# Half-precision routed rows, folded biases and adding result transfers in a fused recurrent block and expert layer

## The chip, the cores and the metric

The kernel is one program on one core of a Trainium2 chip. The metric is device time in microseconds (us) of one execution. Three runs of the kernel before took 832.76, 836.9 and 838.97 us, median 836.9. Engines are called PE (TensorE), DVE (VectorE), ACT (ScalarE), POOL (GpSimd) and SP (SyncE, which here only starts transfers).

## The reference

There are 16 sequences of 256 tokens, 4096 tokens of width 256, and two layers, each wrapped as `x + layernorm(layer(layernorm(x)))`.

```
xp = x @ W_in.T ;  gates = xp @ W_gate.T + b_gate        # 4 heads of 64: i, f, o, c
i = exp(i); f = sigmoid(f); o = sigmoid(o); cd = tanh(c)
c = f*c + i*cd                                           # scan over the tokens
h = o * tanh(c * rsqrt(mean(c*c) + 1e-6) * rms_w)
y = h @ W_out.T

logits = x @ router_weight.T + router_bias               # 16 experts
top 4 of them, softmax over the 4 -> weights
gate, up = split(x @ gate_up_proj[e] + gate_up_proj_bias[e])
act = (clip(up, -7, 7) + 1) * min(gate, 7) * sigmoid(1.702 * min(gate, 7))
out = sum over the 4 experts of weight * (act @ down_proj[e] + down_proj_bias[e])
```

## The kernel before

**Stage 1, the recurrent layer and the routing.** The tokens are cut into 8 blocks (`NBLK`) of 512, a block into 4 subtiles of 128. `steps` (L311) is a software pipeline written out by hand: in step s each engine runs the gates of block s, the norm and output product of block s-1, and the second norm, the routing and the row transfers of block s-2. Inside a step the order on every engine is fixed; 8 gate products (`c` = 0 to 7, L465) pace PE, and ACT evacuates each of them (`gate_chunk`, L679 to L688, with a 128x1024 copy at L667 after the sixth). For block s-2 ACT writes the normalised row x2 with `norm_x1` (L702 to L706) straight into the row buffer, after a wait for `rows_free` (the row buffer's last transfers have landed). DVE chooses the experts (`choose`, L1071) and then does the statistics of block s-1 (`y_stats`, L1034, and `y_norm`, L1039), on which ACT's `norm_y` (L725, L728) waits; behind `norm_y`, ACT makes the input of the next step's gates (`evac_x`, L674). POOL's `scatter` (L884) then sends 16 indirect transfers (L889) for the block: each writes 128 rows of 288 f32 words (256 of x2, 16 expert weights, 16 result places) to the place in `routed` that belongs to an expert.

**Stage 2.** The expert weights are split into a high and a low f16 half (`high` on ACT, L745; `low` on DVE, L1176), beside the last row transfers.

**Stage 3, 144 tiles of 128 routed rows** in order of expert. SP loads a row tile (L415). PE transposes it (two f32 transposes, L585), multiplies a selector by `bias_gu` (L591) to put the expert's bias into the accumulator, then adds six f16 products for gate and up (L597 to L599), two f32 transposes of the activation and six products for down (L617 to L619). ACT and DVE evacuate the row into its two halves, bound gate and up and form the activation. POOL copies the weight and the place of each row out of the row tile (L912 to L917) and writes the 128 result rows with an indirect transfer (L904) to `expert_out`, one row for each of a token's four choices.

**Stage 4.** SP loads `expert_out` in 32 transfers of 512 KB (16.8 MB), POOL adds the choices pairwise (L928), DVE adds the two pairs (L1294), PE adds this to the weighted down biases (L648, L654), and DVE, ACT and DVE make the last norm and the residual; ACT sends the store (L848).

The order of the work in a step comes from these lines on DVE:

```
choose(s - 2, po)
...
y_stats(s - 1, ...)
```

Of the kernel before, what the change touches and what calls it, by code (L numbers as in the profile page):

```python
# [18 lines left out]
P = 128  # L19
# [17 lines left out]
UN = 6  # L37
TURNS = -(-TILES // UN)
TILES = TURNS * UN
HELD = 16  # L40
LIMIT, ALPHA = 7.0, 1.702
LN_EPS, RMS_EPS = 1e-5, 1e-6
MAGIC = float(0x5F3759DF)
ZIN = 8
# [8 lines left out]
PER_TURN = 96  # L53
# [3 lines left out]
C_TILE = C_SEL + 8 * P  # L57
C_TRI16 = C_TILE + TILES
C_PAD = C_TRI16 + E
C_DUMP = C_PAD + ROW  # L60
C_LEN = C_DUMP + UN

B_TRI, B_ONE, B_PICK = 0, 128, 256
B_LEN = B_PICK + E * P


def constants():
    c = np.zeros((P, C_LEN), np.float32)
    p = np.arange(P)
    c[:, C_IDENT:C_IDENT + P] = np.eye(P)  # L70
    c[:, C_HALF:C_HALF + 2] = (p[:, None] // HD) == np.arange(2)
    c[:, C_IOTA:C_IOTA + E] = np.arange(E)
    c[:, C_BASE:C_BASE + E] = np.arange(E) * REGION
    c[:, C_DEST:C_DEST + BT * TOPK] = (TOPK * (P * np.arange(BT)[None, :, None] + p[:, None, None])
                                       + np.arange(TOPK)).reshape(P, -1)
# [5 lines left out]
    c[:, C_TILE:C_TILE + TILES] = np.arange(TILES)  # L81
    c[:E, C_TRI16:C_TRI16 + E] = np.arange(E)[:, None] <= np.arange(E)
    c[:, C_PAD + DIM:C_PAD + DIM + E] = 2 * ZROWS
    c[:, C_DUMP:C_DUMP + UN] = ZROWS + P * np.arange(UN) + p[:, None]
    b = np.zeros((P, B_LEN), np.float32)
    b[:, B_TRI:B_TRI + P] = p[:, None] < p
    b[:, B_ONE:B_ONE + P] = 1.0
    for e in range(E):
        for part in range(3):
            b[32 * part + e, B_PICK + e * P:B_PICK + (e + 1) * P] = 1.0  # L90
    return c, b
# [32 lines left out]
def build(nc, x, w_in, w_gate, b_gate, rms_w, w_out, w_router, b_router, w_gu, b_gu, w_dn, b_dn,  # L124
# [9 lines left out]
    with ctx:  # L134
# [6 lines left out]
        routed = nc.dram_tensor("routed", [PAD0 + P, ROW], f32, kind="Internal").ap()  # L141
        expert_out = nc.dram_tensor("expert_out", [ZROWS + UN * P, DIM], f32, kind="Internal").ap()

# [7 lines left out]
        bias_gu = sb("bias_gu", [P, 2 * FF], bf16)  # L151
        Bdn = sb("Bdn", [E, DIM])
        tab_row = sb("tab_row", [1, TILES], i32)
        tab_e = sb("tab_e", [1, TILES], i32)
        tab_pad = sb("tab_pad", [1, E], i32)
# [5 lines left out]
        KBf = W[:, 0:B_LEN]  # L161
        ident = K[:, C_IDENT:C_IDENT + P]
# [4 lines left out]
        def cut(n, parts=P):  # L167
# [19 lines left out]
            for n, k in zip((0, 1, *range(PARTS + AHEAD - LATE, PARTS + AHEAD)), (PAIRS,) * 6 + (BT, KT))]  # L187

        bias_src = arena[:, stage - KT * BLK - BT * DIM:stage - KT * BLK - BT * DIM + 2 * FF]
        spread = [arena[:, stage - KT * BLK - BT * DIM + 2 * FF + n * P:  # L190
                        stage - KT * BLK - BT * DIM + 2 * FF + (n + 1) * P] for n in range(2)]
        bias_rest = arena[:, stage + 2 * PART:stage + 3 * PART]
        junk = cut(PART // 2).bitcast(bf16)
        rows = [cut(BT * ROW).rearrange("p (j d) -> p j d", j=BT) for _ in range(2)]

        at[0] = 0
        xg = [cut(ROW) for _ in range(UN)]
        xh, xl, ah, al = [[cut(DIM // 2).bitcast(f16).rearrange("p (k t) -> p k t", k=KT) for _ in range(2)]
                          for _ in range(4)]
        gate = [cut(FF) for _ in range(2)]  # L200
        up = [cut(FF) for _ in range(2)]
        sg = [cut(FF) for _ in range(2)]
        glu = [cut(FF) for _ in range(2)]
        act_ = [cut(FF) for _ in range(2)]
        yb = [cut(DIM) for _ in range(UN)]
        dst = [cut(1).bitcast(u32) for _ in range(UN)]
        dstf = [cut(1) for _ in range(UN)]
        wgt = [cut(1) for _ in range(UN)]
        wraw = [cut(1) for _ in range(UN)]

        zz = [cut(2 * DIM).rearrange("p (u d) -> p u d", u=2) for _ in range(2)]
        sT = [cut(BT * P, E) for _ in range(2)]
        ws = [cut(BT * E).rearrange("p (j e) -> p j e", j=BT) for _ in range(2)]
        yz = [cut(BT * DIM).rearrange("p (j d) -> p j d", j=BT) for _ in range(2)]
        zin = [W[:, n * PART:(n + 1) * PART].rearrange("p (k d) -> p k d", k=TOPK) for n in range(ZIN)]
        zs = [W[:, n * PART:(n + 1) * PART].rearrange("p (u k d) -> p u k d", u=2, k=2)
              for n in range(ZIN, ZIN + ZIN // 2)]

# [12 lines left out]
        bR = tiny(E)  # L231
# [16 lines left out]
        dest = tiny(BT * TOPK).rearrange("p (j s) -> p j s", s=TOPK)  # L248
# [9 lines left out]
        gu_hi, gu_lo = tiny(1), tiny(1)  # L258
        oh = sb("oh", [P, BT, TOPK, E])
        prod = sb("prod", [P, BT, TOPK, E])  # L260
        slot_e = sb("slot_e", [P, BT, E])
# [4 lines left out]
        rowf = xT[0:1, 1, 0:TILES]  # L266

# [6 lines left out]
        bias_zero, bias_in, bias_done = sem("bias_zero"), sem("bias_in"), sem("bias_done")  # L274
# [18 lines left out]
        xg_in = [sem(f"xg_in{u}") for u in range(UN)]  # L293
        tr_mm, xh_ready, xl_ready, gu_mm = sem("tr_mm"), sem("xh_ready"), sem("xl_ready"), sem("gu_mm")
        gate_ready, sg_ready, act_ready = sem("gate_ready"), sem("sg_ready"), sem("act_ready")
        aT_mm, ah_ready, al_ready, y2_mm = sem("aT_mm"), sem("ah_ready"), sem("al_ready"), sem("y2_mm")
        y2_ready = sem("y2_ready")
        dst_copied, dst_ready = sem("dst_copied"), sem("dst_ready")
        y_sent = [sem(f"y_sent{u}") for u in range(UN)]
        z_in = [sem(f"z_in{u}") for u in range(ZIN)]  # L300
        zs_ready = sem("zs_ready")
        zz_ready, zz_free = sem("zz_ready"), sem("zz_free")
        sT_mm, sT_ready = sem("sT_mm"), sem("sT_ready")
        rz_ready, yz_ready, yo_ready = sem("rz_ready"), sem("yz_ready"), sem("yo_ready")
        out_sent, ws_ready = sem("out_sent"), sem("ws_ready")
# [20 lines left out]
        def experts(eng, first, n):  # L326

            _, values = nc.values_load_multi_w_load_instructions(
                tab_e[0:1, ds(first, n)], engines=[eng], min_val=0, max_val=E - 1,
                skip_runtime_bounds_check_because="the table holds counts, capped at the last expert")  # L330
            return values

        def tiles(step, name=None):

            known = []
            for j in range(TILES + 3):
                if name and j + 2 >= len(known) and len(known) < TILES:
                    known += experts(name, len(known), min(HELD, TILES - len(known)))
                if name:
                    step(j, known[j] if j < TILES else None, known[j - 3] if j >= 3 else None)  # L340
# [17 lines left out]
        def _(sp):  # L358
# [3 lines left out]
            sp.sem_inc(zz_free, ZIN // 2)  # L362
            sp.sem_inc(y2_ready, 2)
            sp.sem_inc(yz_ready, 2)
# [10 lines left out]
            sp.dma_start(WrT, w_router).then_inc(s_w, 16)  # L375
            sp.dma_start(bG, b_gate).then_inc(s_w, 16)
            sp.dma_start(rmsw, rms_w).then_inc(s_w, 16)
            sp.dma_start(bR, b_router).then_inc(s_w, 16)
# [5 lines left out]
            sp.wait_ge(kb_ready, 1)  # L384

# [5 lines left out]
            for c in range(0, PARTS - LATE, 2):  # L391
                load_weights(c, c + 2, s_moe)
            sp.wait_ge(bias_zero, 1)
            for part in range(3):
                sp.dma_start(bias_src[32 * part:32 * part + E, :], b_gu).then_inc(bias_in, 16)
# [3 lines left out]
            sp.wait_ge(log_mm, NBLK)  # L399
            load_weights(PARTS - 2, PARTS, s_last)  # L400
# [3 lines left out]
            pad = K[:, C_PAD:C_PAD + ROW]  # L404
# [3 lines left out]
            sp.dma_start(routed[PAD0:PAD0 + P, :], pad).then_inc(pad_sent, 16)  # L408
            sp.wait_ge(pad_sent, 16 * (E + 1))
# [3 lines left out]
            def load_tile(j, u):  # L413
                r = sp.value_load(tab_row[0:1, j:j + 1], min_val=0, max_val=PAD0)
                sp.dma_start(xg[u], routed[ds(r, P), :]).then_inc(xg_in[u], 16)  # L415

            for j in range(TILES):
                if j >= UN:
                    sp.wait_ge(tr_mm, j + 1 - UN)
                    sp.wait_ge(dst_ready, j + 1 - UN)  # L420
                load_tile(j, j % UN)
# [4 lines left out]
            z_v = expert_out[0:ZROWS, :].rearrange("(n p k) d -> n p k d", p=P, k=TOPK)  # L426

            def load_z(n, u):
                sp.dma_start(zin[u], z_v[ds(n, 1), :, :, :].rearrange("n p k d -> (n p) k d")).then_inc(z_in[u], 16)

            for u in range(ZIN):
                load_z(u, u)
            with sp.Fori(1, NTILE // ZIN) as i:
                for u in range(ZIN):
                    sp.wait_ge(zs_ready, ZIN * i + (u + 1 - ZIN))
                    load_z(ZIN * i + u, u)
# [4 lines left out]
        def _(pe):  # L441
# [58 lines left out]
            def transposes_x2(t, rw):  # L500
                pe.wait_ge(x2_ready, t + 1)
                for k in range(KT):
                    for j in range(BT):
                        last = nc.tensor.transpose(PS[:, k, j * P:(j + 1) * P], rw[:, j, k * P:(k + 1) * P], ident)
                    last.then_inc(x2T_mm, 1)

            def logits(t, later):
                if later:
                    pe.wait_ge(slot_ready, t)
                pe.wait_ge(x2T_ready, 2 * t + 2)  # L510
# [23 lines left out]
            def step(s, s0, i=None):  # L534
                new, mid, old = on(s0, 0), on(s0, 1), on(s0, 2)
                for c in range(CHUNKS):
# [13 lines left out]
                    if c == 3 and old:  # L550
                        transposes_x2(s - 2, rows[s0 % 2])
# [8 lines left out]
            pe.wait_ge(s_w, 16 * 5)  # L560
# [18 lines left out]
            pe.wait_ge(bias_done, 1)  # L579
            pe.wait_ge(low_done, PARTS + AHEAD)  # L580

            def tile_transposes(j):
                pe.wait_ge(xg_in[j % UN], 16 * (j // UN + 1))
                for k in range(KT):
                    last = nc.tensor.transpose(PS[:, j % 2, k * P:(k + 1) * P],  # L585
                                               xg[j % UN][:, k * P:(k + 1) * P], ident)
                last.then_inc(tr_mm, 1)

            def gate_up(j, e):
                acc = PS[:, 2 + j % 2, :]  # L590
                mm(acc, KB[:, ds(e * P + B_PICK, P)], bias_gu[:, :], start=True, stop=False)  # L591
# [785 lines left out]
```

## Time and profile before

| | |
|---|---|
| runs | 832.76, 836.9, 838.97 us |
| profiled execution | 835.2 us: span 833.4, and 1.8 us around it |
| PE busy | 673.6 us (81%) |
| DVE busy | 668.7 us (80%) |
| POOL busy | 510.6 us (61%) |
| ACT busy | 421.3 us (51%) |
| transfers | 103.87 MB, mean 125 GB/s |

The shares are means over four stages with different limits, so the argument reads the profile stage by stage: a view of busy time in windows for the whole, and the timeline of one engine for the order in which work releases work. In a timeline row the columns are: start in us from the span's start, duration in us, engine and line, operation, output and input, count, and in square brackets the idle time ahead of it on its engine and what ended it. Rows of `xN` put N equal instructions together. The granted clock is the share of full speed that PE was given (1.00 is 2.4 GHz, 0.50 is 1.2 GHz).

### The profile page before, as it was taken

The numbers are of one execution on the slowest core, as the hardware profiler recorded it, in microseconds if no ns is written. First come the engines' busy times: TensorE is split into PE (matmuls) and PEld (weight loads), VectorE is DVE, ScalarE is ACT, GpSimd is POOL, SyncE is SP. The second block draws the span as 40 slices with busy tenths as digits, with TensorE's granted clock in tenths as the row PEclk, the third lists the DMA queues.
The fourth block names the chain that finished last, engine by engine and source line by source line (L and its number), as shares of the span: only waits on it lengthen the run. The fifth ranks groups of instructions, "written<-read, shape, count | busy, mean of one in ns | idle before, by whom it ended". The sixth has DMA issues, their size and how long they took to land.

```text
span 833.4 us, 15299 instructions
## 1 busy us (share of the span) xinstructions
PE 673.6 (81%) x3498; PEld 423.4 (51%) x3546; DVE 668.7 (80%) x1933; ACT 421.3 (51%) x933; POOL 510.6 (61%) x884
## 2 busy tenths in 40 slices
PE   5889998998977120399999999999999999956663
PEld 2355665566556120166666666666666666523331
DVE  4736777886876889399999999999999999928885
ACT  3436576786643556155555555555555555512222
POOL 0000035655474676378888888888888888875440
PEclk9959999999985655699999999999999999965655
DMA  8930012212121555323333343434343344279712
GB/s 309 370 152 0 1 51 79 99 71 85 71 91 63 183 179 173 99 88 105 106 103 107 109 109 105 111 97 113 103 109 108 110 108 108 81 288 361 238 40 101
DMA packets 52522, 103.87 MB, mean 125 GB/s; under 512 B 8608, under 2 KB 37424, under 8 KB 50656
## 3 DMA queue, kind: packets, MB, share of 16 engines
q1 hardware_dynamic: 35168, 61.05, 24.6%
q0 software_dynamic: 13056, 37.77, 12.0%
q10 hardware_dynamic: 4224, 4.19, 1.5%
q8 instruction: 31, 0.51, 0.3%
q14 instruction: 43, 0.35, 0.1%
HBM read 58.53 MB, written 44.45 MB: 124 GB/s over the span
## 4 chain that ended last, share of the span: by engine, by line
POOL 42%; issue 18%; PE 17%; DVE 12%; ACT 3%; DMA 3%; POOLq 2%; SPq 1%; DVEq 1%; ACTq 0%
POOL expert_out L904 18%; POOL routed L889 8%; POOL arena L912 6%; PE PS L465 5%; POOL arena L917 5%; PE PS L496 3%; POOL arena L913 2%; POOL arena L915 2%; DVE small L1003 2%; PE PS L654 2%; PE PS L488 2%; PE PS L473 2%; PE PS L648 1%; DMA routed<-arena,small 1%; PE PS L513 1%
## 5 line engine op out<-in xcount | busy, mean ns | idle before, releaser
L889 POOL DMA_INDIRECT routed<-arena,small x128 | 140.6, 1099 | 199.3 <-DVE small L1131 157.6
L667 ACT ACTIVATE arena<-PS 128x256 f16<-128x256 f32 (+2 forms) x172 | 71.2, 420 | 239.9 <-PE PS L585 171.4
L904 POOL DMA_INDIRECT expert_out<-arena x144 | 154.5, 1073 | 43.2 <-issue 31.0
L465 PE MATMUL PS<-arena 128*128 128x512 f32 x256 | 124.8, 629 | 7.6 <-ACT arena L667 7.6
L597 PE MATMUL PS<-W,arena 128*128 x288 | 109.7, 381 | 2.7 <-issue 0.2
L598 PE MATMUL PS<-W,arena 128*128 x288 | 109.5, 380 | 0.0
L599 PE MATMUL PS<-W,arena 128*128 x288 | 109.4, 380 | 0.0
L585 PE MATMUL PS<-K,arena 128*128 128x128 f32 x288 | 55.9, 276 | 39.0 <-DMA arena<-routed 36.2
L1280 DVE TENSOR_SCALAR arena<-PS,small 128x256 f32<-128x256 f32 x144 | 69.7, 484 | 16.7 <-PE PS L599 5.7
L465 PEld LDWEIGHTS PS<-arena 128*128 128x128 f32 x256 | 48.8, 201 | 61.2 <-issue 50.7
L617 PE MATMUL PS<-W,arena 128*128 x288 | 78.6, 273 | 0.6 <-issue 0.3
L618 PE MATMUL PS<-W,arena 128*128 x288 | 78.7, 273 | 0.0
L619 PE MATMUL PS<-W,arena 128*128 x288 | 78.5, 273 | 0.0
L1281 DVE TENSOR_SCALAR arena<-PS,small 128x256 f32<-128x256 f32 x144 | 77.0, 535 | 0.0
L585 PEld LDWEIGHTS PS<-K,arena 128*128 128x128 f32 x288 | 39.8, 142 | 69.7 <-DMA arena<-routed 37.4
L1287 DVE SCALAR_TENSOR_TENSOR arena<-arena,small 128x256 f32<-128x256 f32 x144 | 70.0, 486 | 5.1
L1265 DVE SCALAR_TENSOR_TENSOR arena<-PS,arena 128x256 f16<-128x256 f32 x144 | 59.7, 415 | 14.3 <-ACT arena L667 14.3
L1270 DVE SCALAR_TENSOR_TENSOR arena<-PS,small,arena 128x256 f16<-128x256 f32 x144 | 68.8, 478 | 0.6 <-ACT arena L667 0.6
L915 POOL TENSOR_SCALAR arena<-arena,small 128x1 f32<-128x1 f32 x144 | 59.8, 416 | 14.4
L667 ACT ACTIVATE arena<-PS,arena 128x256 f32<-128x256 f32 x144 | 67.2, 467 | 1.4 <-POOL arena L917 0.7
L667 ACT ACTIVATE arena<-PS,small 128x256 f16<-128x256 f32 x144 | 65.9, 458 | 0.8 <-PE PS L605 0.8
L831 ACT ACTIVATE arena<-arena 128x256 f32<-128x256 f32 x144 | 59.9, 416 | 3.3 <-DVE arena L1280 3.3
(160 smaller groups left out, 1389.3 us busy)
## 6 DMA issues: line engine op xcount, KB each, us to landing
arena<-routed SPq DMA_DIRECT2D x144, 144.0 KB
W<-expert_out SPq DMA_DIRECT2D x32, 512.0 KB, 6.9
W<-w_gu SPq DMA_DIRECT2D x8, 1024.0 KB, 14.5
X<-x SPq DMA_DIRECT2D x8, 512.0 KB, 5.6
W<-w_dn SPq DMA_DIRECT2D x4, 1024.0 KB, 7.1
out<-X ACTq DMA_DIRECT2D x8, 512.0 KB, 2.9
routed<-K SPq DMA_DIRECT2D x17, 144.0 KB, 1.8
expert_out<-arena POOLq DMA_INDIRECT x144
```

The lines of the kernel that those rows point to most:

```text
L465: last = mm(PS[:, 2 + c % 2, :], WcT[:, k, c * P:(c + 1) * P], xT[:, k, :], start=(k == 0), stop=(k == KT - 1))
L585: last = nc.tensor.transpose(PS[:, j % 2, k * P:(k + 1) * P], xg[j % UN][:, k * P:(k + 1) * P], ident)
L597: mm(acc, xh[j % 2][:, k, :], hi, start=False, stop=False)
L598: mm(acc, xh[j % 2][:, k, :], lo, start=False, stop=False)
L599: last = mm(acc, xl[j % 2][:, k, :], hi, start=False, stop=(k == KT - 1))
L617: mm(acc, ah[j % 2][:, k, :], hi, start=(k == 0), stop=False)
L618: mm(acc, ah[j % 2][:, k, :], lo, start=False, stop=False)
L619: last = mm(acc, al[j % 2][:, k, :], hi, start=False, stop=(k == KT - 1))
L667: return nc.scalar.activation(o, i, ACT.Copy, **kw)
L889: pool.indirect_dma_start(routed, bass.IndirectOffsetOnAxis(ap=idx, axis=0), rows[b][:, jk // TOPK, :], None).then_inc(rows_sent[b], 16)
L904: pool.indirect_dma_start(expert_out, bass.IndirectOffsetOnAxis(ap=dst[u], axis=0), yb[u], None).then_inc(y_sent[u], 16)
L1281: L.send(v.tensor_scalar(up[b], PS[:, 2 + b, FF:2 * FF], gu_hi, gu_lo, ALU.min, ALU.max))
```

## The change

The constants first: result buffers 8 and not 6, result weights and places (`meta`) in 16 buffers, three buffers for some tile tensors, one more tile of distance between the stages of a tile (`A_LAG` 3, `D_LAG` 4), two result sums (`SUMS` 2).

Folding the biases. Column 255 of x2 is set to 1.0 in place of its value; the weights of the other columns have the row of column 255 subtracted, since a normalised row sums to zero, and the row of column 255 then holds the bias. For the router this is done in SBUF. For gate and up it is done by transfers: 16 transfers that add a negated weight row from DRAM to all 128 partitions, after all of `w_gu` is loaded, then a transfer of the bias row. Two DRAM sums are filled with zeros ahead of the weight loads.

```
+            sp.wait_ge(zero_ready, 1)
+            for a in range(SUMS):
+                sp.dma_start(sums[a][0:TOKENS, :].rearrange("(n p) d -> p n d", p=P),
+                             zero.unsqueeze(1).to_broadcast([P, NTILE, DIM])).then_inc(zero_sent, 16)
...
+            pool.wait_ge(nrow_out, 16)
+            pool.wait_ge(s_moe, 16 * (1 + PARTS_GU // 2))
+            for e in range(E):
+                pool.dma_start(W[:, (e + AHEAD) * PART:(e + AHEAD + 1) * PART].rearrange("p (k x) -> p k x", k=KT),
+                               neg_mem[e:e + 1, :].unsqueeze(1).to_broadcast([P, KT, 2 * FF]),
+                               accum_op=ALU.add).then_inc(minus_done, 16)
...
+            sp.wait_ge(minus_done, 16 * E)
+            sp.wait_ge(bias_out, 16)
+            sp.dma_start(W[P - 1:P, AHEAD * PART:(AHEAD + PARTS_GU) * PART]
+                         .rearrange("o (e k x) -> o e k x", e=E, k=KT)[:, :, KT - 1, :],
+                         bias_mem.rearrange("(o e) x -> o e x", o=1)).then_inc(bias_in, 16)
```

The row halves. `norm_x1` writes x2 to its own buffer without the wait for `rows_free`. ACT then writes the high f16 half and DVE the low one, side by side in the row; both have a fixed place in the step.

```
 # ACT
+            def row_high(t, par):
+                act.wait_ge(x2_ready, t + 1)
+                act.wait_ge(rows_free, t + 1)
+                copy(rows16[par][:, :, 0:DIM], x2, scale=float(2 ** X_BITS)).then_inc(hi_ready, 1)
...
                     if c == 5 and old:
+                        if s0 == 2:
+                            act.wait_ge(zero_sent, 16 * SUMS)
+                            act.wait_ge(bias_in, 16)
+                        row_high(s - 2, s0 % 2)
                         weights_exp(s - 2)
...
-            def norm_y(t):
+            def norm_y(t, later):
                 act.wait_ge(r2_ready, t + 1)
+                if later:
+                    act.wait_ge(lo_ready, t)
 # DVE
+            def row_low(t, par):
+                dve.wait_ge(hi_ready, t + 1)
+                v.scalar_tensor_tensor(rows16[par][:, :, DIM:2 * DIM], x2, float(2 ** X_BITS),
+                                       rows16[par][:, :, 0:DIM], ALU.mult, ALU.subtract).then_inc(lo_ready, 1)
...
                     choose(s - 2, po)
+                    row_low(s - 2, po)
```

In the scatter the 16 transfers of a block go one behind the other; it now waits for `lo_ready` too.

The tile loop. SP loads the two halves (1 KB a row) and, as a second transfer, 8 bytes a row of weight and place. PE makes four f16 transposes into one PSUM buffer, which ACT evacuates in one 128x512 copy; the bias product is gone; tanh reads the accumulator; POOL only sends the adding transfer.

```
-                mm(acc, KB[:, ds(e * P + B_PICK, P)], bias_gu[:, :], start=True, stop=False)
...
+                for k in range(2 * KT):
+                    last = nc.tensor.transpose(xT16[:, k * P:(k + 1) * P], xrow[j % UN][:, k * P:(k + 1) * P], ident16[:, :])
...
+            def evac_row(j):
+                act.wait_ge(x_mm, j + 1)
+                if j >= NX:
+                    act.wait_ge(gu_mm, j + 1 - NX)
+                copy(xq[j % NX].rearrange("p k t -> p (k t)"), xT16).then_inc(xq_ready, 1)
...
+                if j >= SUMS:
+                    pool.wait_ge(y_sent[(j - SUMS) % UN], 16 * ((j - SUMS) // UN + 1))
+                pool.indirect_dma_start(sums[j % SUMS], bass.IndirectOffsetOnAxis(ap=dst[j % MU], axis=0),
+                                        yb[u], None, compute_op=ALU.add).then_inc(y_sent[u], 16)
```

The engine programs read their table of tiles 12 entries at a time (`HELD`), SP now two tables of them. DVE's loop keeps the bound of up, `(sg + 1) * gate`, the product and the low half of the activation.

Stage 4. SP loads 16 times 512 KB (8.4 MB), DVE adds the two sums of a group of 512 tokens in one 128x1024 instruction (`sum_two`), PE adds them through a scaled identity, and POOL has no part.

```
+            for g in range(2):
+                sum_two(g)
+            for g in range(NBLK):
+                dve.wait_ge(z_mm, g + 1)
+                if g >= 1:
+                    dve.wait_ge(yz_ready, g)
+                stats(lambda j: PS[:, 2 + 2 * (g % 3) + j // 2, (j % 2) * DIM:(j % 2 + 1) * DIM], mv2, LN_EPS)
+                list(y_norm(rz_ready))
+                if g + 2 < NBLK:
+                    sum_two(g + 2)
+                if g >= 1:
+                    add_z(g - 1)
```

## Rows read from the trace of the kernel before

**Rows 1.** Busy time in windows by stage: us, engines, granted clock, DMA share, GB/s.

```profile
70.00:285.00 215.00, 175.12 (x782) 115.23 (x780) 162.68 (x607) 135.26 (x236) 103.19 (x96) 0.90 0.21 75
...
343.00:735.00 392.00, 380.69 (x2412) 247.54 (x2460) 358.52 (x864) 210.65 (x580) 329.07 (x720) 0.99 0.38 104
735.00:833.00 98.00, 55.04 (x117) 25.87 (x116) 67.79 (x216) 19.89 (x44) 40.67 (x32) 0.57 0.58 214
```

**Rows 2.** Timeline of PE over one tile of stage 3.

```profile
504.04 0.38 PE L585 MATMUL PS<-K,arena 128*128 128x128 f32 x2
...
504.48 0.27 PE L617 MATMUL PS<-W,arena 128*128 x1
504.59 0.27 PE L618 MATMUL PS<-W,arena 128*128 x1
...
505.14 0.38 PE L591 MATMUL PS<-bias_gu,KB 128*128 128x512 bf16 x1
505.35 0.38 PE L597 MATMUL PS<-W,arena 128*128 x1
...
506.65 0.38 PE L585 MATMUL PS<-K,arena 128*128 128x128 f32 x2
```

**Rows 3.** Timeline of PE: first gate product of steps 4, 5 and 6.

```profile
126.45 3.70 PE L465 MATMUL PS<-arena 128*128 128x512 f32 x8 [0.98 <-ACT arena L667]
...
157.15 3.70 PE L465 MATMUL PS<-arena 128*128 128x512 f32 x8 [1.12 <-ACT arena L667]
...
184.64 3.70 PE L465 MATMUL PS<-arena 128*128 128x512 f32 x8 [1.10 <-ACT arena L667]
```

**Rows 4.** Timelines of DVE and ACT late in step 5.

```profile
177.45 1.43 DVE L1003 BATCH_NORM_STATS2 small<-PS 128x6 f32<-128x256 f32 x4 [0.70 <-PE PS L496]
...
179.09 0.69 ACT L688 ACTIVATE W<-PS,small 128x512 f32<-128x512 f32 x1 [1.38 <-PE PS L465]
179.81 1.06 ACT L667 ACTIVATE W<-W 128x1024 f32<-128x1024 f32 x1
182.17 1.93 ACT L728 ACTIVATE W<-PS,small 128x256 f32<-128x256 f32 x4 [0.62 <-DVE small L1058]
```

**Rows 5.** Timeline of DVE in stage 2: one low half of the weights.

```profile
304.47 1.28 DVE L1176 SCALAR_TENSOR_TENSOR W<-W,small 128x1024 f16<-128x1024 f32 x1
```

**Rows 6.** Waits by waiter and releaser: total us, count, longest.

```profile
ACT arena L706 <- POOLq L892: 6.9, 4, 2.2
```

**Rows 7.** PE in the first steps: a window (columns as rows 1) and timeline.

```profile
42.00:44.00 2.00, 0.80 (x4) 0.80 (x4) 1.69 (x11) 1.90 (x3) 0.00 (x0) 0.50 0.97 406
...
43.20 3.58 PE L473 MATMUL PS<-K,W 128*128 128x2 f32 x16 [3.71 <-ACT W L715]
46.64 6.31 PE L465 MATMUL PS<-arena 128*128 128x512 f32 x8
```

**Rows 8.** Early loads (timeline of SP, window) and ACT in step 2.

```profile
23.92 5.31 SPq L388 DMA_DIRECT2D W<-w_gu  x8
...
35.00:40.00 5.00, 3.71 (x9) 1.44 (x8) 3.99 (x16) 1.66 (x3) 0.00 (x0) 1.00 1.00 424
...
95.38 0.20 ACT L739 ACTIVATE small<-small 128x16 f32<-128x16 f32 x1
```

**Rows 9.** Timelines: the last result transfer, and the first row tile's load.

```profile
732.39 0.96 POOL L904 DMA_INDIRECT expert_out<-arena  x1 [0.31 <-issue]
734.86 0.34 SPq L429 DMA_DIRECT2D W<-expert_out  x1
...
342.64 2.58 SPq L415 DMA_DIRECT2D arena<-routed  x3
...
344.77 0.47 PE L585 MATMUL PS<-K,arena 128*128 128x128 f32 x1 [35.64 <-DMA arena<-routed]
```

**Rows 10.** The page's DMA issues: median us from issue to landing.

```profile
W<-expert_out SPq DMA_DIRECT2D x32, 512.0 KB, 6.9
...
out<-X ACTq DMA_DIRECT2D x8, 512.0 KB, 2.9
```

More of the change, by code:

```diff
@@ L200, in build @@
[L200 to L204, printed above, removed]
-        yb = [cut(DIM) for _ in range(UN)]
[L206 to L211, printed above, removed]
+        xrow = [cut(DIM).bitcast(f16) for _ in range(UN)]
@@ L216, in build @@
-        zs = [W[:, n * PART:(n + 1) * PART].rearrange("p (u k d) -> p u k d", u=2, k=2)
-              for n in range(ZIN, ZIN + ZIN // 2)]
+        zin = [W[:, n * PART:(n + 1) * PART].rearrange("p (u d) -> p u d", u=BT) for n in range(SUMS * NBLK)]
         sat = [0]
@@ L324, in steps, with held @@
                 step(s, s)
-        def experts(eng, first, n):
+        def held(table, top, eng, first, n):
             _, values = nc.values_load_multi_w_load_instructions(
-                tab_e[0:1, ds(first, n)], engines=[eng], min_val=0, max_val=E - 1,
-                skip_runtime_bounds_check_because="the table holds counts, capped at the last expert")
+                table[0:1, ds(first, n)], engines=[eng], min_val=0, max_val=top,
+                skip_runtime_bounds_check_because="the table holds counts, capped at the last spare tile")
             return values
@@ L428, in load_z @@
[L428 to L436, printed above, removed]
+            for g in range(NBLK):
+                for a in range(SUMS):
+                    sp.dma_start(zin[SUMS * g + a], sums[a][BLK * g:BLK * (g + 1), :].rearrange("(u p) d -> p u d", p=P)).then_inc(z_in[SUMS * g + a], 16)
@@ L509, in logits @@
                     pe.wait_ge(slot_ready, t)
+                if not later:
+                    pe.wait_ge(wr_ready, 2)
                 pe.wait_ge(x2T_ready, 2 * t + 2)
@@ L656, in _ @@
-            transpose_weights(0, 0)
-            with pe.Fori(0, NBLK // 2 - 1) as i:
-                for b in range(2):
-                    combine(2 * i + b, b)
-            combine(NBLK - 2, 0)
-            combine(NBLK - 1, 1, False)
+                if g >= 3:
+                    pe.wait_ge(yz_ready, g - 2)
+                for u in range(BT):
+                    last = mm(PS[:, 2 + 2 * (g % 3) + u // 2, (u % 2) * DIM:(u % 2 + 1) * DIM],
+                              sT[g % 2][:, u * P:(u + 1) * P], Bdn[:, :], start=(u % 2 == 0), stop=False)
@@ L664, in _ @@
+            for g in range(NBLK):
+                if g + 2 < NBLK:
+                    transpose_weights(g + 2)
+                if g + 1 < NBLK:
+                    biases(g + 1)
+                add_sums(g)
         @block.scalar
@@ new lines, in evac_weights, with norm_z @@
+            def evac_weights(g):
+                act.wait_ge(sT_mm, g + 1)
+                if g >= 2:
+                    act.wait_ge(bias_mm, g - 1)
+                copy(sT[g % 2], PS[0:E, g % 2, :]).then_inc(sT_ready, 1)
+            def norm_z(g):
+                act.wait_ge(rz_ready, g + 1)
+                if g >= 2:
+                    act.wait_ge(yo_ready, g - 1)
+                for u in range(BT):
+                    last = nc.scalar.activation(
+                        yz[g % 2][:, u, :], PS[:, 2 + 2 * (g % 3) + u // 2, (u % 2) * DIM:(u % 2 + 1) * DIM],
+                        ACT.Identity, bias=mr2[:, u:u + 1], scale=r2[:, u:u + 1])
+                last.then_inc(yz_ready, 1)
@@ L874, in _ @@
+            for g in range(2):
+                stage_weights(g)
+            for g in range(2):
+                evac_weights(g)
+            for g in range(2, 4):
+                stage_weights(g)
+            for g in range(NBLK):
+                norm_z(g)
+                if g + 2 < NBLK:
+                    evac_weights(g + 2)
+                if g + 4 < NBLK:
+                    stage_weights(g + 4)
+                if g >= 1:
+                    store(g - 1)
             store(NBLK - 1)
@@ L1301, in add_z @@
-            def add_z(g, b):
-                dve.wait_ge(yz_ready, g + 3)
-                for u in range(BT):
-                    Xu = X[:, ds(BT * g + u, 1), :]
-                    last = v.tensor_tensor(Xu, Xu, yz[b][:, u:u + 1, :], ALU.add)
-                    if u < BT - 1:
-                        yield
-                last.then_inc(yo_ready, 1)
-            def group(g, b, first=False, last=False):
-                def rest():
-                    if not last:
-                        for h in range(2):
-                            sum_pairs(g + 1, 1 - b, h)
-                            yield
-                    if not first:
-                        yield from add_z(g - 1, 1 - b)
-                dve.wait_ge(zz_free, 2 * g + 6)
-                stats(lambda j: PS[:, 2 + 2 * b + j // 2, (j % 2) * DIM:(j % 2 + 1) * DIM], mv2, LN_EPS)
-                alternate(y_norm(rz_ready), rest())
@@ L1325, in _, with sum_two @@
-            for h in range(2):
-                sum_pairs(0, 0, h)
-            group(0, 0, first=True)
-            with dve.Fori(0, NBLK // 2 - 1) as i:
-                L.start(i, 28)
-                group(2 * i + 1, 1)
-                group(2 * i + 2, 0)
-            L.stop(NBLK // 2 - 1)
-            group(NBLK - 1, 1, last=True)
-            list(add_z(NBLK - 1, 1))
+            def sum_two(g):
+                for a in range(SUMS):
+                    dve.wait_ge(z_in[SUMS * g + a], 16)
+                if g >= 2:
+                    dve.wait_ge(z_mm, g - 1)
+                v.tensor_tensor(zz[g % 2], zin[SUMS * g], zin[SUMS * g + 1], ALU.add).then_inc(zz_ready, 1)
@@ L1338 @@
+            add_z(NBLK - 1)
 def kernel(**inputs):
```

455 lines of the change are left out of this document (226 added, 229 removed).

## The prediction

> **What bounds the kernel now.** Busy time in windows by stage came first [rows 1]. In the tile stage PE is busy 380.69 of 392 us; in the recurrent stage PE has 175.12 of 215 and DVE 162.68; in the end stage no engine is full, PE gets a granted clock of 0.57 and POOL works 40.67 us. So a product removed from a tile counts in full, while work added to a recurrent step counts by its place in the order.
>
> Next, timelines. A tile takes 506.65 - 504.04 = 2.61 us on PE, and 505.14 to 505.35 of it is the bias product, 0.21 [rows 2]. Recurrent steps start at 126.45, 157.15 and 184.64, so an even step takes 30.70 and an odd one 27.49; PE stands still 1 us between steps, waiting for ACT's `evac_x` [rows 3]. Late in a step the chain is DVE's statistics of block s-1 (177.45), ACT's `norm_y` (182.17), `evac_x`, next gates (184.64) [rows 4]: whatever stands ahead of the statistics moves the next step.
>
> **End stage: -27.** It takes 98.6 us (734.86 to 833.4 [rows 9]). After: half the bytes, no POOL. DVE is then the longest chain: statistics to normed output took 182.17 - 177.45 = 4.7 us for the same four subtiles [rows 4], and `sum_two` and `add_z` are 128x1024, each priced by the low half at 1.28 [rows 5]; 8 x (4.7 + 2 x 1.28) = 58. Ahead stand the first loads and a sum (about 6, from the 6.9 of a 512 KB load under full traffic [rows 10]); behind, a last norm 1.93 [rows 4], an add 1.28 and a store 2.9. Together 70 to 72, so -27. Bounds: PE's low clock may add 5, and DVE free of POOL may give 5 more.
>
> **Tile stage: -26.** The bias product gives 144 x 0.21 = -31. The two f32 transposes of the row become four f16 ones. No row shows a 128-column f16 product. L617 to L618, 256 columns, start 0.11 apart; half is 0.055, an estimate, so four take 0.22, and the four f32 transposes between 504.04 and 504.48 take 0.11 each, so two are 0.22 as well [rows 2]: no change. The upper bound is 0.11 each: +0.22 a tile, +32 in all. I take 0.055, as it scales the row of the same type. The Trainium skill, page *TensorE: Matmul & The Clock Gate*, section *Back-to-back issue gap*, gives about 81 ns for a sustained product of 128 columns with its weight load; by that the four would take 0.32 and the stage would save about 16, not 31. No run here shows such a product yet. The other engines have less to do per tile than before (POOL had 329.07, ACT 210.65, DVE 358.52 of 392 [rows 1]: the copy of gate, the row's low half and POOL's four small operations go), so they stay below 2.4. One more step of lag costs 2.4, table reads at the start about 2, a later last landing about 1. The adding transfer is treated as a rival.
>
> **The row halves: +30.** `row_high` stands behind the L667 copy, which ends at 180.87, and is the same size, 1.06: 181.9. `row_low`, priced by [rows 5], takes 1.28 more: 183.3. It stands between `choose` and the statistics on DVE, so these begin at 183.3 instead of 177.45, 5.9 late [rows 4]. Behind them everything is late by as much: `y_norm`, `norm_y` (which also waits for `lo_ready`, already there), `evac_x` and PE's next gates. Steps 2 to 7 have it: 6 x 5.9 = 35. Against this, `norm_x1` no longer waits for the scatter: even steps lose their extra 3.2 (30.70 against 27.49 [rows 3]; the wait itself is 6.9 in four times [rows 6], and work behind it amplifies it), -6 for steps 4 and 6. Step 8 has `row_low` ahead of the low halves of weights, +1.3. The bounds: +20 if part of DVE's later work then runs beside the delay, +40 if the `rows_free` wait only moves to `row_high`. The scatter itself, 16 transfers in a row, is as before.
>
> **The clock: +13.** After the change PE has nothing between its last gates of a step and the next: about 7 us instead of 1. The row near it: PE idle for 3.71 us ahead of 43.20, with a granted clock of 0.50 in the window 42 to 44, and the next eight gate products took 6.31 instead of 3.70 [rows 7, 3]. That is 2.6 a step; five steps, 13. Below: 0, if the clock holds or the gates are waiting for ACT anyway; above 20.
>
> **The first block's wait: +12.** ACT waits in step 2 behind the gate of chunk 5, at about 95.4 (its `weights_exp` stands there [rows 8]), for `zero_sent` and `bias_in`. All that PE evacuates through ACT is queued behind. Loads of w_gu were sent at 23.92, and 424 GB/s is what the queue reached [rows 8]. Zeros, 8.4 MB at that rate, 20 us; w_gu as much: 24 + 40 = 64 to 67. Then 16 accumulations of 512 KB: POOL needs 0.96 to issue a transfer of 128 rows [rows 9]; each accumulation has 128 x 2 rows, so 16 x 1.92 = 31, while the data at the load rate take 20. So they end at 67 + 31 or somewhat later, about 98 to 107; the bias row adds two landings of about 2.5. 102 to 112 against 95.4: 7 to 17, I take 12. No row shows an adding transfer: below, 0 if the descriptors are bigger; above, several times the data's time. The Trainium skill, page *Collectives: The Full Stack*, section *The bandwidth ceiling: the fold count and why AG ≠ RS ≠ AR*, says that an add in the transfer reads two sources over one ring and so gets half the rate; by that the data take 40 us instead of 20, and the wait is the upper one, 17.
>
> **Sum.** -27 - 26 + 30 + 13 + 12 = +2 to +4, taken as +3.5 on the profiled span of 833.4: 836.9, and with the 1.8 around it 838.7. The profiled execution (835.2) is 1.7 below the median of 836.9, inside the runs' spread.
>
> **Rivals.**
> *The adding transfers bound the tiles (slower).* POOL sends transfer j only when j-2 has landed. With T from start to landing, a tile can't be shorter than T/2. A plain transfer started at 732.39 and had landed by 734.86: T = 2.5. Adding needs a read of DRAM as well; a row tile's load took 342.64 to 344.77, 2.13 [rows 9], so about 4.6, T/2 = 2.3, just under PE's 2.39. It decides from T = 4.8. T = 5.2 takes the stage's gain (144 x 0.21 = +30, 869), T = 6 means 3.0 a tile, 144 x 0.6 = +88 (927). For: each row is a read, an add and a write. Against: the 128 rows are spread over the transfer engines, so read and write overlap. Chance 0.13.
> *The f16 transposes cost 0.11 each (slower).* PE's tile stays at 2.61: 839 + 32 = 871. The page named above would have it at 839 + 15 = 854. Chance of a dear transpose of either size: 0.12.
> *The accumulations take 45 us longer than the sum has them (slower).* ACT then stands until about 150, 883. Speaking for it: no row prices them. Chance 0.09.
> *The clock holds and the accumulations hide (faster).* 838.7 - 25 = 814. For: granted clock 0.90 over the recurrent stage, which has pauses already, though shorter ones [rows 1, 3]; the waits may fall into PE's slack. Chance 0.23.
> *The change doesn't do what it says:* an order on an engine makes the halves or transfers serial with other work, and the removed wait for `rows_free` comes back at `row_high` in full, +6: 845. Chance 0.03.
> Central sum 0.40; its own range is 822 to 855 by the bounds of the parts, 0.10 of it faster, 0.20 the same, 0.10 slower.
>
> **How the numbers follow.** This kernel's runs vary by about 1%: under 828.5 is faster, over 845.3 slower. Faster: 0.23 + 0.10 = 0.33. Same: 0.20 and most of the last rival, 0.22. Slower: 0.13 + 0.12 + 0.09 + 0.10 and the rest, 0.45. The likeliest single case is the central sum: 839. The range reaches down to 806, past the 814 of the faster rival by the end stage's and the row halves' lower bounds, and up to 890, past the half transposes and long accumulations; outside it lie a turnaround of T above 5.5 and a gain of all parts at their best, some 2 in 10.
>
> **What would show it.** End stage: POOL empty, its length near 71, DVE its longest chain. Tiles: a period of 2.4 on PE and no waits of POOL for a transfer's landing; waits of POOL of over 1 us per tile show the turnaround, and a period of 2.6 with PE full shows the transposes. Row halves: the statistics begin 5.9 later after the gate of chunk 5 and the steps take about 33 instead of 30.7 and 27.5. Clock: the first eight gate products of a step above 3.70. First block: ACT idle in step 2 for 7 to 17 us, released by the bias row's transfer. The prediction is wrong if the statistics wait for nothing, or if one transfer kind is several times as slow as its rows here.

## The result and the profile after

The changed kernel takes 898.76 us (median; 897.1 to 900.46) against 835.98 (832.47 to 840.56) in the same rounds: a ratio of 1.0754, 95% interval 1.0728 to 1.0781. It is slower by 63 us; the forecast was 839 with a range up to 890, so the time lies outside the range. The direction with the largest chance, slower, came true, but largely by luck: 44 of the 60 us above the forecast are in the end stage, and in none of the cases that made up that chance did the end stage get slower.

The span is 898.4 us, 65.0 longer than before. Three rows cut it into the same three parts as before; they are SP's first load of a row tile, its first load of the sums, and the page's span line.

```profile
414.83 0.37 SPq L460 DMA_DIRECT2D arena<-routed  x1
...
782.38 18.49 SPq L470 DMA_DIRECT2D W<-sums  x15
...
span 898.4 us, 13989 instructions
```

| part | before | after | difference | forecast |
|---|---|---|---|---|
| up to the first row tile | 342.64 | 414.83 | +72.2 | +55 (row halves 30, clock 13, first block 12) |
| tiles, up to the first load of results | 392.2 | 367.6 | -24.7 | -26 |
| end stage | 98.5 | 116.0 | +17.5 | -27 |

The largest miss is the end stage: 44 us. The second is the first block's wait. The tiles came out as worked out. Windows by stage, with the columns of [rows 1], say what each part is limited by now:

```profile
96.00:123.00 27.00, 2.93 (x18) 1.62 (x16) 0.00 (x0) 0.72 (x2) 0.00 (x0) 0.63 0.99 193
...
415.00:782.00 367.00, 356.67 (x2620) 234.97 (x2620) 252.18 (x576) 246.28 (x582) 223.50 (x144) 0.98 0.69 105
782.00:898.00 116.00, 53.87 (x100) 26.79 (x100) 50.57 (x184) 18.71 (x42) 0.00 (x0) 0.57 0.34 109
```

In the first window (us 96 to 123) almost nothing computes (PE 2.93 of 27 us), while the transfer engines are full (0.99) at only 193 GB/s. In the second PE is busy 357 of 367 us, as before the change. In the third no engine is busy even half the time, PE's granted clock is 0.57 and the transfer engines are busy a third of the time: no single engine is the limit, it is a chain. The timelines of ACT, PE and DVE over one group of the end stage show it; the brackets give the idle time and what ended it.

```profile
799.39 0.57 ACT L710 ACTIVATE arena<-PS 16x512 f32<-16x512 f32 x1
...
800.01 3.78 PE L684 MATMUL PS<-Bdn,arena 16*128 16x256 f32 x8 [6.71 <-ACT arena L710]
803.72 3.78 PE L691 MATMUL PS<-W,arena 128*128 128x512 f32 x4
...
807.64 1.43 DVE L1063 BATCH_NORM_STATS2 small<-PS 128x6 f32<-128x256 f32 x4 [8.92 <-PE PS L691]
...
812.19 1.93 ACT L922 ACTIVATE W<-PS,small 128x256 f32<-128x256 f32 x4 [12.09 <-DVE small L1119]
...
814.00 0.57 ACT L710 ACTIVATE arena<-PS 16x512 f32<-16x512 f32 x1
```

The view of the chain that ended last gives start, duration, engine, tile and line; it has the statistics of the first, seventh and eighth group:

```profile
792.97 1.44 DVE small L1063 x4
...
880.70 1.44 DVE small L1063 x4
885.26 1.10 ACT W L922 x3
...
887.28 1.44 DVE small L1063 x4
```

Read it as a loop. ACT's copy of the transposed expert weights (799.39) releases the products with the down biases on PE (L684), and the sums of the group before (L691) are queued behind these on PE. DVE's statistics wait for L691, ACT's norm (L922) waits for DVE, and the next copy stands behind that norm on ACT (814.00). One turn takes 814.00 - 799.39 = 14.6 us and gives one group. From the first group's statistics (792.97) to the seventh's (880.70) there are six such turns, 88 of the 116 us. The eighth group has no bias products ahead of its sums, and its statistics follow after 6.6 us (887.28). DVE's own work per group is close to what the forecast said, 4.6 + 1.23 + 1.22 (812.19 - 807.64, L1347 and L1352 in the same group), but each piece waits.

In the recurrent stage the first gates of steps 3 to 7 start here, with the idle time of PE ahead of them; [rows 3] show 3.70 us for the same eight and idle times of 1 us:

```profile
131.78 6.44 PE L499 MATMUL PS<-arena 128*128 128x512 f32 x8 [32.85 <-ACT arena L710]
168.88 6.66 PE L499 MATMUL PS<-arena 128*128 128x512 f32 x8 [6.53 <-ACT arena L710]
204.69 5.83 PE L499 MATMUL PS<-arena 128*128 128x512 f32 x8 [6.53 <-ACT arena L710]
241.18 6.35 PE L499 MATMUL PS<-arena 128*128 128x512 f32 x8 [6.53 <-ACT arena L710]
278.22 6.59 PE L499 MATMUL PS<-arena 128*128 128x512 f32 x8 [6.63 <-ACT arena L710]
```

Step 3 starts at 131.78, before at 99.08: +32.7. The four steps to 278.22 take 36.6 us each, before 29.0: +30.4. From there to the first row tile it is 9.1 more, which makes the 72.2. What stands ahead of step 3 is one wait of ACT, behind POOL's sixteen accumulating transfers:

```profile
73.74 19.95 POOL L969 DMA_DIRECT2D W<-neg_mem  x16 [73.29 <-DMA W<-w_gu]
...
122.53 1.06 ACT L710 ACTIVATE arena<-W 128x1024 f16<-128x1024 f32 x1 [26.27 <-DMA W<-bias_mem]
```

POOL issued all sixteen within 20 us, but the chain of waits has the last of them landing at 119.5, where SP sends the bias row that waits for them (`119.53 2.93 DMA W<-bias_mem` in the view of the chain). From 73.74 that is 45.8 us for 8.4 MB, 183 GB/s, where plain loads reached 424 [rows 8]. That the adding itself is the reason is not shown: these transfers also come from POOL's queue, in rows of 2 KB and out of one row of DRAM for all partitions, and no run tells these apart.

DVE's order late in step 3 shows the place of `row_low` (L1152), waiting for ACT's high half and pushing the statistics (L1063) behind it. The first two rows, from the view of the chain, are ACT's evacuation of the gate of chunk 5 (L731) and the high half (L710):

```profile
157.91 0.70 ACT W L731
159.59 1.05 ACT arena L710
...
160.66 1.22 DVE L1152 SCALAR_TENSOR_TENSOR arena<-W,arena 128x1024 f16<-128x1024 f32 x1 [5.12 <-ACT arena L710]
161.81 1.42 DVE L1063 BATCH_NORM_STATS2 small<-PS 128x6 f32<-128x256 f32 x4
```

And one tile on PE, from the first row transpose to the next:

```profile
600.82 0.39 PE L622 MATMUL PS<-ident,arena 128*128 128x128 f16 x4
601.04 0.39 PE L639 MATMUL PS<-K,arena 128*128 128x128 f32 x2
...
603.22 0.39 PE L622 MATMUL PS<-ident,arena 128*128 128x128 f16 x4
```

The period is 2.40 us, and the four f16 transposes take 601.04 - 600.82 = 0.22. POOL's adding transfers (L984) did wait for the landing of earlier ones, a sign that the prediction had named for the turnaround; in this row of waits, 79.7 us in 66 waits, the longest 2.1:

```profile
POOL sums L984 <- DMA sums<-arena: 79.7, 66, 2.1
```

Over 144 tiles that is 0.55 us a tile, and PE is busy for 357 of 367 us all the same, so these waits did not set the period.

### The profile page after: what moved, and what is told of

The parts are those of the page before. It is cut to its first block, busy times and chain, and to the rows that moved or that the text cites. A ratio compares the mean times of both kernels' runs of the same rounds, so it can differ in the third digit from the quotient of the medians.

```text
span 898.4 us, 13989 instructions
## 1 busy us (share of the span) xinstructions
PE 661.8 (74%) x3690; PEld 417.6 (46%) x3690; DVE 544.9 (61%) x1629; ACT 463.2 (52%) x941; POOL 392.2 (44%) x292
## 4 chain that ended last, share of the span: by engine, by line
PE 57%; DMA 11%; DVE 9%; issue 6%; POOL 6%; ACT 5%; SPq 5%; ACTq 0%; DVEq 0%; POOLq 0%
PE PS L499 8%; PE PS L632 7%; PE PS L631 7%; PE PS L633 7%; POOL routed L960 4%; DMA W<-neg_mem 4%; PE PS L622 4%; PE PS L639 3%; PE PS L651 3%; PE PS L652 3%; PE PS L653 3%; PE PS L691 3%; DMA sums<-arena 3%; DVE small L1063 3%; PE PS L684 3%
## 5 line engine op out<-in xcount | busy, mean ns | idle before, releaser
L984 POOL DMA_INDIRECT sums<-arena x144 | 223.5, 1552 | 145.2 <-DMA sums<-arena 79.7
L499 PE MATMUL PS<-arena 128*128 128x512 f32 x256 | 137.9, 686 | 61.4 <-ACT arena L710 61.4
L1335 DVE TENSOR_SCALAR arena<-PS,small 128x256 f32<-128x256 f32 x144 | 78.3, 544 | 110.0 <-ACT arena L897 106.8
L897 ACT ACTIVATE arena<-PS,small 128x256 f32<-128x256 f32 x144 | 68.2, 474 | 104.1 <-PE PS L633 104.1
L710 ACT ACTIVATE arena<-PS 128x512 f16<-128x512 f16 (+2 forms) x172 | 100.4, 590 | 35.8 <-PE PS L622 20.3
L622 PE MATMUL PS<-ident,arena 128*128 128x128 f16 x576 | 56.4, 221 | 38.5 <-DMA arena<-routed 37.5
L622 PEld LDWEIGHTS PS<-ident,arena 128*128 128x128 f16 x576 | 44.2, 99 | 73.6 <-issue 41.8
L710 ACT ACTIVATE arena<-PS,arena 128x256 f32<-128x256 f32 x144 | 69.7, 484 | 3.8 <-PE PS L653 3.8
L710 ACT ACTIVATE arena<-PS,small 128x256 f16<-128x256 f32 x144 | 68.6, 477 | 0.0
L731 ACT ACTIVATE W<-PS,small 128x512 f32<-128x512 f32 x48 | 32.8, 685 | 69.2 <-PE PS L499 69.1
L922 ACT ACTIVATE W<-PS,small 128x256 f32<-128x256 f32 x32 | 15.4, 562 | 101.7 <-DVE small L1119 101.7
L1336 DVE SCALAR_TENSOR_TENSOR arena<-arena,PS 128x256 f32<-128x256 f32 x144 | 59.1, 410 | 0.0
```

Source lines behind the costliest of these rows:

```text
L499: last = mm(PS[:, 2 + c % 2, :], WcT[:, k, c * P:(c + 1) * P], xT[:, k, :], start=(k == 0), stop=(k == KT - 1))
L622: last = nc.tensor.transpose(xT16[:, k * P:(k + 1) * P], xrow[j % UN][:, k * P:(k + 1) * P], ident16[:, :])
L710: return nc.scalar.activation(o, i, ACT.Copy, **kw)
L984: pool.indirect_dma_start(sums[j % SUMS], bass.IndirectOffsetOnAxis(ap=dst[j % MU], axis=0), yb[u], None, compute_op=ALU.add).then_inc(y_s ...
L1335: L.send(v.tensor_scalar(up[j % 2], acc[:, FF:2 * FF], gu_hi, gu_lo, ALU.min, ALU.max))
```

## The experiments

The theory after the first look has three losses that have nothing to do with each other: the loop in the end stage, the place of `row_low` (with the clock behind it), and the wait for `bias_in`. Each was undone alone, then all together. Times of the kernel before in these rounds: 837.3 us for the first four runs, 835.93 for the last two. The changed kernel was not run in them; its 898.76 us stands beside 835.98 for the kernel before, so differences against it carry 1 to 2 us from the rounds.

**e1_end_order: PE's order in the end stage.**

```
+                add_sums(g)
                 if g + 1 < NBLK:
                     biases(g + 1)
-                add_sums(g)
```

> Edit: in the end stage PE adds the sums of group g before it makes the biases of group g+1. Theory (a closed loop): a group takes 14.6 us because biases(g+1) waits for a copy that ACT makes behind norm_z(g-1), and add_sums(g) is queued behind biases(g+1), so DVE's statistics of g wait for ACT's norm of g-1 and nothing overlaps. Then the edit takes a group to 7.3 to 8.6 us, the end stage from 116 to 70 to 80 us, the run from 899 to 855 to 863 us. Rival (the products themselves): the f32 products at half clock, 3.78 us each, or the loads of the sums set the 14.6; then the groups stay above 13 us and the run within 890 to 900.

Measured 857.81 us (853.73 to 862.69), ratio 1.0251 [1.0184, 1.0318] to before. The end stage, in the columns of [rows 1]:

```profile
782.00:856.00 74.00, 47.26 (x108) 24.05 (x108) 50.42 (x184) 18.75 (x42) 0.00 (x0) 0.66 0.53 170
```

DVE is busy for as long as in the changed kernel (50.42 against 50.57 us) in 74 us instead of 116. The loop is the cause: 41 us from the order of two calls, with the same instructions. The 71 us of the prediction are near what the operations allow; the order of the queue did not.

The clock has a part in the length of a turn. In the changed kernel each of the two groups of products took 3.78 us; in this run, where PE has shorter pauses and a granted clock of 0.66 in the stage instead of 0.57, some take half of it:

```profile
807.77 1.99 PE L684 MATMUL PS<-Bdn,arena 16*128 16x256 f32 x8
...
810.13 1.88 PE L691 MATMUL PS<-W,arena 128*128 128x512 f32 x4
```

With these durations a turn of the loop would take about 14.6 - 1.8 - 1.9 = 10.9 us, an estimate, still more than DVE's 7 a group. No run changed the clock and left the order as it was, so how the 41 us divide is not shown.

**e2_low_after_stats: row_low behind the statistics.**

```
                     choose(s - 2, po)
-                    row_low(s - 2, po)
...
                 if mid:
                     list(y_norm())
+                if old:
+                    row_low(s - 2, po)
```

> Edit: row_low stands behind the statistics and y_norm of block s-1 on DVE, not ahead of them. Theory (place of row_low): the statistics begin about 4.6 us earlier in steps 2 to 7, the steps fall from 36.6 to about 32 us, 6 x 4.6 = 28 us; and PE's pause between steps falls from 6.5 to about 2 us, so if the pause is what drops the clock, the first eight gate products of a step return from 6.4 to 3.7 and 5 x 2.7 = 13 come on top: run at 857 to 871. Rival (row_high): what delays the step is ACT's high half and its wait for rows_free; then the steps stay at 36 us and the run within 890 to 900.

Measured 869.38 us (861.53 to 873.93), ratio 1.0358 [1.029, 1.0426]. First gates of steps 4 to 7:

```profile
160.78 3.70 PE L499 MATMUL PS<-arena 128*128 128x512 f32 x8 [2.22 <-ACT arena L710]
...
190.68 5.40 PE L499 MATMUL PS<-arena 128*128 128x512 f32 x8 [2.14 <-ACT arena L710]
...
222.33 3.70 PE L499 MATMUL PS<-arena 128*128 128x512 f32 x8 [2.12 <-ACT arena L710]
...
252.46 5.27 PE L499 MATMUL PS<-arena 128*128 128x512 f32 x8 [2.36 <-ACT arena L710]
```

PE's pause falls from 6.5 to 2.2 us and the steps to 30.9 on average ((252.46 - 128.70) / 4, step 3 starting at 128.70). The place of `row_low` was the cause; the rival, ACT's high half, would have left the pause. The gain is 29 us and not the 41 of the upper end: the pauses ahead of steps 3 to 7 gave back 22 us (28 expected, over six steps), and the first eight gates of these steps 8 (13 expected), since three of the five still ran slowly.

The pause is 2.2 us and not the 1 of the kernel before, and this is still `row_low`: x2 and the output of `norm_y` (L777) lie in one buffer, and `norm_y` waits for `lo_ready`, so it starts when `row_low` has ended:

```profile
186.90 1.22 DVE L1152 SCALAR_TENSOR_TENSOR arena<-W,arena 128x1024 f16<-128x1024 f32 x1
...
188.21 1.93 ACT L777 ACTIVATE W<-PS,small 128x256 f32<-128x256 f32 x4 [0.71 <-DVE arena L1152]
```

**e3_wait_for_reads: what the first block waits for.** The buffers that ACT and DVE write from step 2 on are read by two small transfers (and by the zeros), not by the one that the kernel waited for.

```
                             act.wait_ge(zero_sent, 16 * SUMS)
-                            act.wait_ge(bias_in, 16)
+                            act.wait_ge(nrow_out, 16)
+                            act.wait_ge(bias_out, 16)
```

> Edit: in step 2 ACT waits for the two small transfers that read the shared buffer (nrow_out, bias_out) and the zeros, no longer for bias_in, which ends behind the 16 accumulations; the wait for bias_in ahead of the first squares in step 3 stays. Theory (a wait for more than is needed): the 26.3 us of ACT go, about 4 us come back in step 3, the run at 873 to 879. Rival (the accumulations themselves hold the steps, by memory ports, the queue or the squares' wait): the stall only moves to step 3 and the run stays within 890 to 900.

Measured 872.06 us (868.51 to 877.47), ratio 1.0443 [1.0375, 1.0511]: 27 us less than the changed kernel, just under the 873 to 879 that were expected. Step 3 starts at 101.76, with the pause of any other step, and part of the stall returns a step later, ahead of step 4 (a pause of 8.34 instead of 6.5):

```profile
101.76 6.58 PE L499 MATMUL PS<-arena 128*128 128x512 f32 x8 [6.47 <-ACT arena L710]
139.53 6.47 PE L499 MATMUL PS<-arena 128*128 128x512 f32 x8 [8.34 <-ACT arena L710]
```

**e4_one_in_flight: how long an adding transfer's turnaround is.**

```
-                if j >= SUMS:
-                    pool.wait_ge(y_sent[(j - SUMS) % UN], 16 * ((j - SUMS) // UN + 1))
+                if j >= 1:
+                    pool.wait_ge(y_sent[(j - 1) % UN], 16 * ((j - 1) // UN + 1))
```

> Edit: the adding transfer of tile j waits until that of tile j-1 has landed, so one is in flight and the tile period is one turnaround T. Theory (the turnaround is just under two periods): T is 4.4 to 4.8 us, a tile takes as long, and the run is 280 to 350 us longer. Rival (a short turnaround, waits on POOL come from elsewhere): T is 2.5 to 3.2 us and the run is at most 115 us longer.

Measured 1213.74 us (one run), 315 us more than the changed kernel. POOL's transfers stand 4.47 to 4.63 us apart:

```profile
602.81 1.54 POOL L984 DMA_INDIRECT sums<-arena  x1 [3.42 <-ACT arena L710]
607.37 1.54 POOL L984 DMA_INDIRECT sums<-arena  x1 [3.01 <-ACT arena L710]
611.84 1.54 POOL L984 DMA_INDIRECT sums<-arena  x1 [2.94 <-ACT arena L710]
616.47 1.54 POOL L984 DMA_INDIRECT sums<-arena  x1 [3.08 <-ACT arena L710]
```

So the turn from one send to the next is about 4.6 us with one in flight, and with two in flight 2.3 fits under PE's 2.40 with 0.1 to spare. Not all of it is the time to the landing, for which the prediction had worked out 4.6; the view of the transfers gives that, in its last column, as 3.8:

```profile
sums<-arena POOLq DMA_INDIRECT x144, 3.8
```

The other 0.8 us or so lie between the landing and POOL's next start. So the number that decides came out as estimated, but partly by luck. (The trace names ACT as the releaser; the edit is only in POOL's wait for the landing. The ACT copy that starts at 606.68 is for a tile seven further on than the one that POOL sends at 607.37, and by its code it waits for the same landing, that of the transfer of 602.81: it is the last event and not the limit.)

**e5_three and e6_three_zeros_late: all three, and the zeros moved.** e5 is the three edits together. e6 moves the two transfers of zeros behind the loads of w_gu:

```
-            for a in range(SUMS):
-                sp.dma_start(sums[a][0:TOKENS, :]...).then_inc(zero_sent, 16)
...
             for c in range(0, PARTS_GU, 2):
                 load_weights(c, c + 2, s_moe)
+            for a in range(SUMS):
+                sp.dma_start(sums[a][0:TOKENS, :]...).then_inc(zero_sent, 16)
```

> Edit: the three edits of the runs before together (sums ahead of the next biases on PE, row_low behind the statistics, ACT's wait for the two reading transfers). Theory (three separate losses): 41 us of the end stage, 29 of the steps and 27 of the first block add up, and the run takes 899 - 41 - 29 - 27 = 802 us, at most 8 more since the second wait for bias_in in step 3 is met sooner when the steps are shorter; that is faster than the kernel before by 3 to 4 per cent. Rival (they share a cause, or the loss moves to the next wait): the gains overlap and the run is at 825 or more.

> Edit: as the three edits together, and the zeros of the two sums are sent behind the loads of w_gu, not ahead of them. Theory (the accumulations wait for w_gu, which waits for the zeros in the queue): the accumulations begin some 20 us earlier, bias_in ends before ACT asks for it in step 3, and what is left of that wait goes: 0 to 8 us less than with the three edits. Rival (zeros and accumulations then compete for the same transfer engines, and zero_sent is late for ACT in step 2): no gain, or up to 10 us more.

e5 measured 798.4 us (796.32 to 804.46), ratio 0.9566 [0.9519, 0.9612]: 4.3% faster than the kernel before, and 802 was expected from adding the three gains. They do not share a cause. Its end stage takes 70.2 us, from the first load of the sums to the end of its span of 794.5, which is what the forecast had for it:

```profile
724.25 19.94 SPq L470 DMA_DIRECT2D W<-sums  x16
...
span 794.5 us, 13989 instructions
```

e6 measured 814.2 (813.06 to 818.36), ratio 0.9747 [0.9702, 0.9793], 16 more than e5; the expectation was wrong, and its rival right in kind but too small, with at most 10 us. ACT's wait is now one for the zeros, and the window from 80 to 90 shows the transfer engines full at 232 GB/s:

```profile
80.00:90.00 10.00, 9.18 (x47) 6.18 (x45) 3.03 (x6) 6.16 (x11) 0.00 (x0) 0.83 1.11 232
...
115.64 1.06 ACT L710 ACTIVATE arena<-W 128x1024 f16<-128x1024 f32 x1 [18.09 <-DMA sums<-arena]
```

The accumulations did begin earlier, but the zeros now shared the transfer engines with them. These rows are e6's; the last is the median of the two transfers of zeros from issue to landing, 21.5 in e5:

```profile
50.41 19.95 POOL L970 DMA_DIRECT2D W<-neg_mem  x16 [49.96 <-DMA W<-w_gu]
...
113.02 0.60 SPq L427 DMA_DIRECT2D W<-bias_mem  x1
...
sums<-arena SPq DMA_DIRECT2D x2, 4096.0 KB, 67.6
```

The accumulations began 22.7 us earlier than in e5 (73.11) but were done only 5.7 earlier (113.02 against 118.72). Part of the 67.6 is time behind the loads of w_gu, which stand ahead of the zeros in SP's order and landed at 49.96; the later of the two landed at about 115.6, when ACT goes on.

## Why the prediction was wrong

**End stage (-27; measured +17.5): the failed step.** "DVE is then the longest chain" added up what DVE does in a group and took the sum for the period. The durations were right (4.6 of statistics and norm, 1.23 and 1.22 for the adds; with the order put right the stage takes 74 us in e1 and 70 in e5, where 70 to 72 was forecast). What was not followed is the order on the other two engines: PE put the next group's bias products ahead of this group's sums, and ACT put the input of these products behind the norm of the group before. The term was read as a maximum over the engines; it was a sum around a loop, 14.6 us a group instead of 7.3. That DVE would be the busiest engine, which the prediction took as its sign, says nothing about a period.

**First block (+12; measured 26.3).** The mechanism, place and releaser were right, the size was not: the accumulations took 45.8 us for 8.4 MB. The prediction took POOL's issue (31 us) as their limit; POOL issued in 20, and the transfer engines were full for longer than that (0.99 in the window from 96 to 123). The Trainium skill, page *Collectives: The Full Stack*, section *The bandwidth ceiling: the fold count and why AG ≠ RS ≠ AR*, speaks of the two source reads of an add, there in a reduction between cores; by that the prediction had 40 us for the data, and the trace, with 183 against 424 GB/s, agrees with a rate of somewhat less than half, though it does not show the reason. That they end late also had a part before them: w_gu landed at 73 and not at 64 to 67, since SP sent its first load only at 49.19, where 24 + 20 = 44 was assumed. The wait itself was for more than the reuse of the buffer needs, which e3 shows.

**Row halves and clock (+30 and +13; measured 45.9 for both, 72.2 less the 26.3).** Right. From the gate of chunk 5 to the next step's first gates takes 5.4 us longer (157.91 to 168.88, 10.97, against 179.09 to 184.64, 5.55 [rows 4, 3]) where 5.9 was forecast; the eight gates take 6.4 on average instead of 3.70, +2.7 where +2.6 was forecast, 13 us in five steps. The even steps lost their extra time as forecast: all steps are now within 35.8 to 37.1. The cause of the clock's fall was only read from rows (in this kernel a pause of 6.5 us is followed by 5.8 to 6.7 us each time, in e2 one of 2.1 to 2.4 by 3.70 or about 5.3, so the pause alone does not settle it); no run held the pause fixed and changed the clock alone.

**Tiles (-26; measured -24.7).** Right: four f16 transposes take 0.22 us, so 0.055 each, as scaled from the 256-column row; the 0.32 that the prediction had from the Trainium skill, page *TensorE: Matmul & The Clock Gate*, section *Back-to-back issue gap*, is not seen. The period is 2.40 instead of 2.61, 30 us in 144 tiles, and PE stays the bound. The other 5.6 us stand beside the 5.4 that were forecast for the lag, the table reads and the last landing; no row here divides them.

**The rivals.** The turnaround of the adding transfers did not decide; it was estimated at 4.6 from two rows, and e4 found a turn of 4.6, of which 3.8 to the landing: it would have decided from 4.8. The dear transposes fell. The long accumulation was true in kind and a third of its size: 14 us of the 45 that it supposed. The faster rival, that clock and accumulations cost nothing, fell. That the end stage would get slower stood in no rival; its bounds were both gains. Some sums are off in the last figure (144 x 0.21 is 30 in one place and 31 in another, 181.9 + 1.28 is 183.2 and not 183.3); none moves the forecast by more than 1 us.

## What to carry to other kernels

The cost of a stage that is rewritten is read by walking one turn of its loop through every engine's queue, in the order in which the calls stand, and by asking for each wait what is queued behind it; the busiest engine's sum is only the lower bound. Here the same instructions took 116 or 74 us by the order of two calls. Work for an older block that is put ahead of the step's critical chain costs its full wait, however short it is itself (1.2 us of `row_low` cost 5.4 a step). A semaphore that guards a buffer should stand for the last reader of that buffer; here it stood for a later transfer, for which ACT waited 26 us.

## What the runs showed of the hardware

The sixteen accumulating transfers into SBUF moved 183 GB/s of their payload where plain loads moved 424; what of this is the adding, the row length or the queue is not shown. Zeros written to DRAM beside them (e6) moved with them at 232 GB/s in all, and the accumulations, 45.6 us in e5, took 62.6.

An adding indirect transfer of 128 rows of 1 KB took 1.54 us of POOL's time, where the plain one took 0.96 in [rows 9]. It landed 3.8 us after its issue, and with one in flight the next could start after about 4.6.
